# Two turns of an output, and two splits of GpSimd, in other slots of a fused two-layer graph attention kernel

## What was changed

In layer 1's outputs, the second half's turn (`finish`, -2, 1) now stands behind the first `h1_turn` of slot 10 instead of before it, and the first half's turn (`finish`, -1, 0) in slot 32 instead of 31. The splits of q and k of part 1 on GpSimd stand in slots 39 and 41 instead of 37 and 38; the split of `n_turn` part 1 stays in slot 40, so that of k comes behind it.

```diff
 FILLS = (
-    ("k0", 1, 1, 2), ("out_proj", 0, 1, 7), ("v0", 1, 0, 8), ("v0", 1, 1, 9), ("finish", -2, 1, 10),
-    ("h1_turn", 0, 0, 10), ("h1_turn", 0, 1, 11), ("mv", 0, 0, 14), ("mv", 0, 1, 15), ("mv", 0, 2, 17), ("mv", 0, 3, 19),
-    ("q1", 0, 0, 22), ("k1", 0, 0, 23), ("q1", 0, 1, 26), ("n_turn", 0, 0, 27), ("k1", 0, 1, 29), ("finish", -1, 0, 31),
+    ("k0", 1, 1, 2), ("out_proj", 0, 1, 7), ("v0", 1, 0, 8), ("v0", 1, 1, 9), ("h1_turn", 0, 0, 10),
+    ("finish", -2, 1, 10), ("h1_turn", 0, 1, 11), ("mv", 0, 0, 14), ("mv", 0, 1, 15), ("mv", 0, 2, 17), ("mv", 0, 3, 19),
+    ("q1", 0, 0, 22), ("k1", 0, 0, 23), ("q1", 0, 1, 26), ("n_turn", 0, 0, 27), ("k1", 0, 1, 29), ("finish", -1, 0, 32),
...
-    ("q1_parts", 0, 1, 37), ("k1_parts", 0, 1, 38),
+    ("q1_parts", 0, 1, 39), ("k1_parts", 0, 1, 41),
```

## The computation

```python
# layer 0: 4 heads of 64
h = relu(layernorm(x))
attn = softmax(where(adj, (h@Wq) @ (h@Wk).T * scale, -max))
x = x + (attn @ (h@Wv)) @ Wo + bo
# layer 1: 8 heads of 32
h = relu(layernorm(x))
m = h @ map_w.T + map_b
n = m / max(norm(m), 1e-8)                        # by head
p = softmax(where(mask, -1e10, q @ k.T / sqrt(32))) * keep     # q, k from m
a = (n @ n.T > 0.1) * p
x = x + relu((a @ (h @ gcn_map_w.T + gcn_map_b)) @ gcn_W.T / (a.sum(-1) + 1))
```

## The kernel as it stood

| what | value |
|---|---|
| median of 3 runs | 1508.65 us (1508.33 to 1509.99) |
| the profiled execution's own time | 1509.9 us |
| its span | 1508.1 us |
| TensorE matmul busy | 1458.5 us, 97% |
| ScalarE busy | 1132.5 us, 75% |
| VectorE busy | 1079.1 us, 72% |
| GpSimd busy | 889.5 us, 59% |
| granted TensorE clock, mean | 0.995 |

### Its profile

How to read it: one execution, slowest core, us unless ns; L and a number is a source line. 1 busy time by engine, 2 the same in 40 slices (tenths; PEclk the granted TensorE clock), 3 DMA queues, 4 the chain that set the end, 5 groups by cost and what they waited for, 6 DMA issues and landing times.

```text
span 1508.1 us, 42772 instructions
## 1 busy us (share of the span) xinstructions
PE 1458.5 (97%) x15214; PEld 1143.7 (76%) x15214; DVE 1079.1 (72%) x3417; ACT 1132.5 (75%) x2693; POOL 889.5 (59%) x1188
## 2 busy tenths in 40 slices
PE   8998999999999999999999999999999999998897
PEld 7666777787777777777777777777777777776775
DVE  5555767777777767767777676777767777777797
ACT  3555787877778787787878777787787878777687
POOL 3665756747476583756747476583756747473520
PEclk9999999999999999999999999999999999999999
DMA  4005332243213334232243223334232243213260
GB/s 140 30 2 217 101 132 98 113 155 127 113 60 135 130 127 150 87 128 88 113 155 127 113 66 120 140 127 152 87 126 87 113 155 127 114 47 154 82 238 16
DMA packets 88960, 173.19 MB, mean 115 GB/s; under 512 B 12464, under 2 KB 55984, under 8 KB 88752
## 3 DMA queue, kind: packets, MB, share of 16 engines
q1 hardware_dynamic: 88080, 168.36, 30.1%
q10 hardware_dynamic: 672, 2.10, 0.4%
HBM read 27.81 MB, written 8.39 MB: 24 GB/s over the span
## 4 chain that ended last, share of the span: by engine, by line
PE 70%; issue 8%; DVE 6%; POOL 5%; ACT 4%; SPq 4%; DMA 1%; ACTq 1%; DVEq 0%; POOLq 0%
PE work L477 16%; PE turn L457 15%; PE score L490 8%; PE work L528 7%; PE score L500 7%; PE work L534 6%; PE score L495 5%; PE work L612 3%; PE work L457 3%; SPq L371 3%; DVE prob L661 2%; ACT prob L795 2%; POOL parts L928 1%; DMA stacks<-parts 1%; POOL parts L926 1%
## 5 line engine op out<-in xcount | busy, mean ns | idle before, releaser
L661 DVE CUSTOM_DVE_ANT_0 prob<-score,mask_sb 128x512 f32<-128x512 f32 x768 | 523.0, 683 | 292.5 <-PE score L490 211.7
L795 ACT ACTIVATE prob<-prob,row_min 128x512 f32<-128x512 f32 x768 | 560.1, 729 | 86.9 <-DVE row_min L661 82.0
L804 ACT COPY prob_t<-turn 128x512 f32<-128x512 f32 x768 | 447.3, 584 | 234.7 <-PE turn L457 232.3
L457 PE MATMUL turn<-ident,prob 128*128 128x128 f32 x3072 | 463.4, 273 | 9.2 <-POOL prob L979 7.0
L457 PEld LDWEIGHTS turn<-ident,prob 128*128 128x128 f32 x3072 | 378.3, 141 | 104.2 <-POOL prob L979 15.6
L673 DVE SCALAR_TENSOR_TENSOR prob<-score,prob 128x512 f32<-128x512 f32 x512 | 350.7, 686 | 6.4 <-ACT prob L795 4.1
L979 POOL TENSOR_SCALAR prob<-prob,sum 128x512 f32<-128x512 f32 x256 | 177.5, 696 | 227.9 <-DVE sum L669 219.5
L495 PE MATMUL score<-stacks 128*128 128x512 f32 x512 | 233.1, 456 | 15.2 <-DVE row_min L661 12.1
L500 PE MATMUL score<-stacks 128*128 128x512 f32 x512 | 227.3, 447 | 2.0 <-DVE row_min L661 1.0
L500 PEld LDWEIGHTS score<-stacks 128*128 128x128 f32 x512 | 96.6, 190 | 100.9 <-issue 85.2
L795 ACT ACTIVATION_READ_ACCUMULATOR prob<-prob,row_min 128x1 f32 x768 | 149.2, 194 | 0.0
(11 more groups left out here) (106 smaller groups left out, 2064.7 us busy)
## 6 DMA issues: line engine op xcount, KB each, us to landing
stacks<-parts SPq DMA_DIRECT2D x378, 256.0 KB, 2.5
stacks<-parts SPq DMA_DIRECT2D x252, 128.0 KB, 2.4
tok<-x_dram SPq DMA_DIRECT2D x16, 512.0 KB, 4.0
adj_raw<-adj_dram SPq DMA_DIRECT2D x32, 256.0 KB, 4.9
x_kept<-x_dram SPq DMA_DIRECT2D x16, 512.0 KB, 4.3
out_dram<-x_kept SPq DMA_DIRECT2D x16, 512.0 KB, 3.1
stacks<-parts ACTq DMA_DIRECT2D x6, 256.0 KB, 3.8
stacks<-parts ACTq DMA_DIRECT2D x4, 128.0 KB, 3.8
```

Of the source, the lines that this page charges most:

```text
L457: return nc.tensor.transpose(dst, src, ident[:, :])
L661: nc.vector.tensor_tensor_reduce(out=prob[:, r, :], in0=score_bank[plan.score_ring[u.n] % SCORE_BANKS][:, :], in1=(mask0, mask1)[layer][:, ...
L795: nc.scalar.activation(prob[:, r, :], prob[:, r, :], ACT.Exp, bias=row_min[:, r:r + 1], scale=-1.0, accum_out=total).then_inc(exped, 1)
L804: nc.scalar.copy(prob_t[:, u.n % TURN_RING].rearrange("p c q -> p (c q)"), turn_bank[u.n % 2][:, :]).then_inc(turn_copied, 1)
```

## Measured

The edit hardly moved the run time (-0.45%).

The changed kernel takes 1502.21 us (median of 6 runs, 1500.32 to 1505.05) against 1508.91 us (6 runs, 1507.56 to 1510.50): ratio 0.9955, 95% interval 0.9942 to 0.9968. It is faster by 6.7 us.

The account below looks back on a forecast made before the run. TensorE, busy 97% of the span, was taken to set the end, so only what opens or closes its gaps counts. The terms were 1508.65 - 8 - 1 + 2, about 1501.5 us, 8 times in 10 between 1495 and 1506.

Parts of the forecast that it names:

- late splits of q and k behind the row's normalisation: GpSimd, slots 37 and 38 to 39 and 41: row normalised some 2 us before TensorE's slot 42 turn; about -8 us.
- finish turn, slot 31 to 32: VectorE: TensorE's 0.78 us mask wait goes, nearly all given back at slot 33's mask; -1 us, at most -10.
- the two turns of slot 10 exchanged: Slot 10: second h1 turn needs the bank ScalarE frees later; 0.15 to 0.25 us in each of 15 bodies, +2 us.
- The way to the other side: Finish and swap bring a new 0.6 us bank wait per body, k split gives back part; about 1512 us; slower 0.05.

## Review

### Why the prediction was right, and where its terms were off

The whole was forecast as about 1501.5 us (1495 to 1506; the terms add up to 1501.65) and measured as 1502.21. Its three terms, in microseconds over the run:

| part | forecast | that part alone | added to the parts above it |
|---|---|---|---|
| late splits of q and k behind the row's normalisation | -8 | -7.5 (1500.64 against 1508.14) | -7.5 |
| finish turn, slot 31 to 32 | -1 | -1.0, within the noise (1507.18) | -3.1 (1497.53 against 1500.64) |
| the two turns of slot 10 exchanged | +2 | +4.2 (1512.30 against 1508.14) | +4.7 (1502.21 against 1497.53; +3.9 by each one's own runs of the kernel before) |

The large term held, in mechanism and nearly in size. Where the parts are added one after the other, the two small ones are each off by some 2 us or more in opposite directions, and that these misses cancel is luck. The runs of each part alone add up to -4.3 us, and the whole brought -6.7; the noise of the single figures, 1.5 to 2.5 us each, doesn't allow to say whether the parts act on each other.

**The main cause of the gain is the order on GpSimd.** Slots 37 and 38 held the splits of q and k, the first of which may not overwrite its buffer before the stack transfers have read it. These came up to 2.10 us late in the steady bodies and 5.40 in the last graph. Behind the wait and the splits (3.8 us) stood the normalisation of a softmax row whose sum was ready earlier. This is that order in the kernel before:

```profile
557.99 0.16 DVE L669 RECIPROCAL sum<-sum 128x1 f32<-128x1 f32 x1
558.01 0.61 POOL L926 CAST parts<-q_whole 128x512 fp32r<-128x512 f32 x1 [1.51 <-DMA stacks<-parts]
558.71 1.29 POOL L928 TENSOR_TENSOR parts<-q_whole,parts 128x512 fp32r<-128x512 f32 x1
559.95 0.61 POOL L926 CAST parts<-tok_v 128x512 fp32r<-128x512 f32 x1
...
560.64 1.29 POOL L928 TENSOR_TENSOR parts<-tok_v,parts 128x512 fp32r<-128x512 f32 x1
561.91 1.38 POOL L979 TENSOR_SCALAR prob<-prob,sum 128x512 f32<-128x512 f32 x2
```

The row's reciprocal is done at 558.15, and the normalisation starts at 561.91 although nothing but the queue holds it. The Trainium skill (TensorE: Matmul & The Clock Gate, the table at its head) calls the queue of GpSimd a strict FIFO; this trace agrees. TensorE, which needs the row in slot 42, stood for about a microsecond. Before, the six slots from the X scores of slot 37 to those of slot 43 took 10.85 to 12.66 us; with the splits behind the normalisation they take 10.85 us in every steady body. With the splits moved alone the kernel took 1500.64 us against 1508.14, so this part by itself brings 7.5 us. With only the k split moved, GpSimd still waited for the transfer and the six slots took 10.85 us all the same (the kernel 1501.11 us against 1508.59): it takes the late transfer and the work of both splits together to hold TensorE up.

**The size was right partly by luck.** The forecast took TensorE's 7.0 us of waits for normalised rows and rounded up for restarts. Of these 7.0, 1.67 us (1.32 and 0.35) are in the head, whose splits the change doesn't move (the 0.35 was gone after it all the same). What fills the gap is that the six slots lose more than the listed waits: 5.3 us of waits stand for 4.85 + 1.93 = 6.8 us in them. Also, this loss differs between executions: 6.8, 9.3 and 7.4 us in three that have both splits in their old slots. One trace gives the size of such a term only roughly.

**The finish turn: given back in the steady bodies as forecast, and a gain in the tail that was missed.** Two VectorE operations, 1.3 us together, stood before a mask that TensorE waited for, 0.78 us in each body and the largest of its waits, 12.1 us in all. Moved behind that mask they still stand before the next one, on which hang two exponentials and the ScalarE copy that frees the bank of the next product with values. TensorE now waits for that copy, 0.47 us a body, and the product starts only 0.09 us earlier than before: the six slots take 10.09 us instead of 10.19. With this part alone the kernel took 1507.18 us, ratio 0.9993 (0.9984 to 1.0003). What the forecast missed is the tail, behind the last X scores: there the same move brings 1.7 us, seen with the splits moved as well (128.7 against 130.4 us, and 1497.53 against 1500.64 for the whole kernel). Why the runs with the finish turn alone show 1.0 us and not 3.1 stays open; their interval reaches to a gain of 2.4 us. In the one profiled execution with it alone the steady bodies were 0.1 us shorter and the tail 2.0, but the late transfers cost 9.3 us instead of the 6.8 before; whether the move causes that isn't shown.

**The swap in slot 10: mechanism right, size too small.** This is the term that missed. The swap makes the second h1 turn wait for the bank that ScalarE frees, which was put at 0.15 to 0.25 us a body and entered as +2 us. Measured are 0.27 us in each of 13 steady bodies, and +4.2 us with the swap alone. The copy ends 0.22 us behind the turn's old start (685.98 against 685.76 in the kernel before), and the turn starts 0.05 us behind the end of the copy (685.16 against 685.11 in the kernel with the swap alone). Even the forecast's upper figure, 15 x 0.25 = 3.8 us, is nearly twice the 2 that went into the sum. Beside the moved finish turn the swap costs 4.7 us: 13 times 0.27, and 1.4 us in the tail, where it takes back most of what the finish turn brings (130.1 us with it against 128.7 without).

**The way to the other side came in part only.** It had a new wait of 0.6 us for a bank in each body, and the k split giving back part of the gain. Such waits did arise, 0.47 us for the product with values, but in place of the 0.78 us for the mask and not on top of it, and 0.27 us in slot 10, which is paid in full. The k split behind the n split gives nothing back that can be told: with k alone in slot 41 the kernel took 1501.11 us against 1508.59. The change would have been better without its third part: 1497.53 us with splits and finish turn alone.

### What to carry to other kernels

In an in-order engine, put work that waits for a transfer behind the work that the critical engine needs next, even if it costs the engine nothing on average: GpSimd was 59% busy and its order still cost 7.5 us. Before crediting a removed wait, follow the freed engine to its next meeting with the others: removing the largest wait in the list, 0.78 us a body, made a body 0.1 us shorter, and removing the second brought 7.5 us. Look at the tail by itself: there the same move was worth 1.7 us at once. Compare the same stretch in every body and not two spans, since the fixed stretches agree to 0.02 us where executions differ by microseconds, and test the parts of a change together as well as alone.

### What the runs showed that was not expected

- The stack transfers, identical in every body, complete with a scatter of some 2 us between bodies and executions. Some of their issues on the queue take longer too: in the kernel before, two took 1.11 and 1.41 us in the body with the 1.51 us wait, where most took 0.60. That this is the cause isn't shown.
- With nothing in the steady bodies waiting for the transfers, the runs still scatter: the whole change ran from 1500.32 to 1505.05 us in 6 runs, and the kernel before from 1504.68 to 1510.28 in the 18 beside the experiments. The two shortest runs of the whole change had a mean granted clock of 1.000, the longest 0.995.
